# Reordering the pair units and the last head group of an adaLN attention and ternary FFN kernel

## The chip, the cores and the metric

One core of a Trainium2 chip runs the whole kernel. The metric is device time in microseconds of one launch, the median of several runs. TensorE (PE) does the matrix products, VectorE (DVE), ScalarE (ACT) and GpSimd (POOL) the elementwise work, and SyncE (SP) issues nearly all DMAs. The engines run their own instruction streams and meet only at semaphores.

## The reference

```python
def ada_block(x, c, ...):                      # x (8,128,256), c (8,256)
    shift1, scale1, gate1, shift2, scale2, gate2 = split(c @ ada_w + ada_b, 6)
    x1 = ln(x) * (1 + scale1) + shift1
    q, k, v = x1 @ qkv_w + qkv_b               # 16 heads of 128
    attn = softmax(q @ k.T * 128**-0.5) @ v
    x = x + gate1 * (attn @ out_w + out_b)
    x2 = ln(x) * (1 + scale2) + shift2
    return x + gate2 * (gelu(x2 @ ffn_w1 + ffn_b1) @ ffn_w2 + ffn_b2)

def ternary_ffn(x):                            # weights rounded to -s, 0, +s in groups of 64
    h = relu(x @ ternary(W_fc).T) ** 2
    return rms_norm(h) @ ternary(W_proj).T

y = ada_block(x, cond);  out = y + ternary_ffn(y)
```

## The kernel before, in words

Every engine's stream is written out by hand; no scheduler moves anything. All 1024 tokens stay in SBUF, in two halves ("quads") of 512 tokens (4 sequences). Float32 products are made of three products of rounded parts: a value is split into a high part `..._hi` (ACT, a copy) and a low part `..._lo` (the rest, by POOL or DVE), and `split_mm` adds hi*hi, hi*lo and lo*hi (lines 1192 to 1194, one row of 512 columns each).

Attention runs in 32 units: 4 groups G of 4 heads, and in each group j = 0 to 7 (head j mod 4, quad j // 4). The unit i = 8G + j holds, on PE: `scores` of i (bank BS), `transpose_p` of i-1, `pv` of i-1 (bank BO), `out_half` twice (the output product) of i-2. On DVE it holds `o_lo_part` of i-2, the row maxima `negmax`, `probT` (the copy of the transposed probabilities), and the reciprocals `rinv`. ACT does the exponentials and `o_hi_part` of i-1. POOL multiplies the probabilities by `rinv` (`normalise`, line 379), which `transpose_p` waits for.

Into these units PE also takes the projections of the next heads. A **pair unit** (j = 4, 0, 1, 2 in the loop over G; 12 executions in all) makes q and k of both quads from seven products p1 to p7, in Strassen's manner. They share a bank and need copies between them: p1, then a copy, p6 (`pair_p6`), then ACT's copy `u2` (line 543), p7, then ACT's copy `u3` (line 530), p4. p5 and p3 go into another bank. A **value unit** (j = 3, 5, 6, 7) makes v. The loop (`Fori`, line 1478) runs three times, from j = 2 to the j = 1 of the next group.

The last group's units j = 2 to 7 are written out (`last_unit` on PE, `unit(..., last=True)` elsewhere). They have no pair products; in them lie, besides, the split of the FFN's weights (`w1_hi`, `w1_lo`, `w2_hi`, `w2_lo` in four parts each), the last quarter of the ternary weights (`ternary_scale` and `ternary_compare` on DVE make `t_scale`, `t_thr`, `t_up`, `t_dn`; `ternary_signs` and `ternary_values` on POOL follow), and the way into the FFN for quad 0: `gate_y(0)` on DVE (line 922, two products of yT by the gate), PE's `transpose_y`, `add_residual` (xr), `stats_of(2)` (four BN_STATS, four aggregations), `rstd_of(2)` on POOL, `normalise(2)` on DVE (line 807, four instructions), `transpose_x(2)` on PE, and `modulate(2)` on ACT and DVE, which ends with the parts `x_hi` and `x_lo` for `first_ffn1`. In the last unit POOL's `w2_lo_part(3)` also waits for `normalise(2)` (`xn_done`).

In the texts below unit 6 and unit 7 are the j = 6 and j = 7 of the last group; `pv(5)` is the `pv` of its j = 5, and so on.

Of the kernel before, what the change touches and what calls it, by code (L numbers as in the profile page):

```python
# [27 lines left out]
NG = H // HG  # L28
# [29 lines left out]
def adaln_block(nc, x, cond, ada_w, ada_b, qkv_w, qkv_b, out_w, out_b, ffn_w1, ffn_b1, ffn_w2, ffn_b2,  # L58
                w_fc, w_proj, out):
    ctx = ExitStack()  # L60
    with ctx:
# [175 lines left out]
        W1_AT = {2: 0, 3: 1, 4: 2, 5: 3}  # L237

# [96 lines left out]
        def _(pool):  # L335
# [71 lines left out]
            def unit(G, j, last=False):  # L407
# [10 lines left out]
                if j == 2:  # L418
                    if last:
                        w2_lo_part(0)  # L420
                        w2_lo_part(1)
                    wo_lo_part(1, 2 * G + 2)
                if last:
                    if j == 3:
                        ternary_signs(G)
                    if j == 4:
                        ternary_values(G)
                    if j in W1_AT:
                        w1_lo_part(W1_AT[j])
                    if j == 6:  # L430
                        w2_lo_part(2)
                        rstd_of(2)
                    if j == 7:
                        pool.wait_ge(xn_done, 3)
                        w2_lo_part(3)
# [43 lines left out]
        def _(act):  # L479
# [97 lines left out]
            def w1_hi_part(n):  # L577
                act.wait_ge(w1_in, 16)
                hi_part(w1_hi[:, n * TQ:(n + 1) * TQ], raw_w1[:, n * TQ:(n + 1) * TQ], w1_h)

# [3 lines left out]

            def cast_ternary(loaded):
                act.wait_ge(tern_in, loaded)
                nc.scalar.activation(t_bf[:, :], t_raw[:, :, :].rearrange("p a b -> p (a b)"), ACT.Copy).then_inc(t_cast, 1)
# [5 lines left out]
            def unit(G, j, last=False):  # L593
# [14 lines left out]
                if last and j == 2:  # L608
                    keep_k0(HG - 1, 7)
                    w2_hi_part(0)  # L610
                    w2_hi_part(1)
# [5 lines left out]
                if last and j == 5:  # L617
                    w1_hi_part(W1_AT[j])
                if last and j == 6:
                    w2_hi_part(2)  # L620
# [10 lines left out]
                if j == 1:  # L631
                    wo_hi_part(0, 16 * G + 16)
                    cast_ternary(32 * G + 32)
                if j == 2:
                    wo_hi_part(1, 16 * G + 16)
                    if not last:
                        wqk_hi_part(0, 32 * G + 64)
                if last:
                    if j in W1_AT and j != 5:
                        w1_hi_part(W1_AT[j])  # L640

# [32 lines left out]
            cast_ternary(32)  # L674
# [6 lines left out]
            modulate(2, SHIFT2, SCALE2, bank[0:2])  # L681
            keep_p(NU - 1)

            act.wait_ge(half_set, 1)
            nc.scalar.activation(scratch[:, :], neg_half[:, :], ACT.Gelu)
            w2_hi_part(3)
# [16 lines left out]
            for c in range(NC):  # L703
                ffn1_gelu(0, c)
                if c == 0:
                    o_hi_part(NG - 1, UG - 1)
# [72 lines left out]
        def _(dve):  # L779
# [4 lines left out]
            def stats_of(e, src):  # L784
# [901 lines left out]
```

## Time and profile before

| | us |
|---|---|
| median of 3 runs (352.85 to 352.89) | 352.88 |
| the profiled execution | 352.85 |
| its span in the profile | 351.0 |
| PE busy | 342.3 (98%) |
| DVE, ACT, POOL busy | 222.3, 220.4, 149.2 |

The profiled execution's own time is 1.85 us above its span, for what lies around it. A row of the timeline gives the start, the duration, the engine, the line and the operation, written tile first. PE's durations are modelled and overlap: three 128x512 products in a row start 0.23 us apart, although each is shown with 0.39 us. So what PE loses is read from the distance between starts, and only large gaps are shown as idle.

### The profile page before, as it was taken

Reading aid. Unit: us, or ns where it says so; the run is one execution under the profiler, and the core shown is the slowest. Engines: PE = TensorE matmul, PEld = TensorE weight load, DVE = VectorE, ACT = ScalarE, POOL = GpSimd, SP = SyncE. Lnnn points to the kernel's source line nnn. Section 1 sums busy time; section 2 is a strip of 40 time slices with the busy share of each in tenths; the row PEclk is TensorE's granted clock in tenths of the full one; section 3 lists DMA queues with packets and bytes.
Section 4 is the critical chain, followed back from the end, with each engine's and each line's share of the span. In section 5 each row is a group of like instructions: output and inputs, shape, how many; then the busy total and the mean of one; then the engine's idle time right before and its main releaser. Section 6 shows DMA issues by size and latency. Waiting matters only on the chain.

```text
span 351.0 us, 5897 instructions
## 1 busy us (share of the span) xinstructions
PE 342.3 (98%) x1962; PEld 293.3 (84%) x1962; DVE 222.3 (63%) x387; ACT 220.4 (63%) x560; POOL 149.2 (43%) x138
## 2 busy tenths in 40 slices
PE   8899999999999999999999999999989999999995
PEld 7788888889888888888888988888878888789884
DVE  5876756654555664546465444694866876577796
ACT  2673566667566656757665675766488546875593
POOL 2571329736544955634684573588321100000000
PEclk9999999999999999999999999999999999999999
DMA  6953003200300320030210011010000000000002
GB/s 175 360 190 119 3 0 120 62 1 3 119 2 2 118 60 0 0 119 0 63 56 0 0 45 75 0 60 3 0 3 0 0 2 0 2 0 1 0 33 90
DMA packets 12322, 16.53 MB, mean 47 GB/s; under 512 B 704, under 2 KB 8976, under 8 KB 12304
## 3 DMA queue, kind: packets, MB, share of 16 engines
q1 hardware_dynamic: 12160, 16.17, 14.1%
q8 instruction: 10, 0.16, 0.2%
q10 hardware_dynamic: 144, 0.13, 0.1%
q14 instruction: 8, 0.07, 0.1%
HBM read 15.25 MB, written 1.05 MB: 46 GB/s over the span
## 4 chain that ended last, share of the span: by engine, by line
PE 65%; issue 20%; DVE 9%; ACT 2%; POOL 1%; DMA 1%; POOLq 0%; ACTq 0%; DVEq 0%
PE bank L1192 15%; PE bank L1194 14%; PE bank L1193 14%; PE bank L1276 8%; PE bank L1259 7%; PE bank L1265 3%; ACT prob L559 1%; DVE o_lo L912 1%; DMA xt<-in_x_dram 1%; PE bank L1392 1%; DVE stats L787 1%; DVE negmax L976 1%; DVE xr L964 1%; ACT o_hi L520 1%; POOL rstd L374 1%
## 5 line engine op out<-in xcount | busy, mean ns | idle before, releaser
L379 POOL TENSOR_TENSOR prob<-prob,rinv 128x512 f32<-128x512 f32 x32 | 37.2, 1161 | 58.5 <-DVE rinv L991 58.1
L559 ACT ACTIVATE prob<-bank,negmax 128x128 f32<-128x128 f32 x128 | 45.5, 366 | 23.9 <-DVE negmax L976 23.9
L1276 PEld LDWEIGHTS bank<-probT,vals 128*128 128x128 f32 x256 | 33.2, 191 | 4.3 <-issue 1.4
L520 ACT ACTIVATE o_hi<-bank,bias 128x512 fp32r<-128x512 f32 x32 | 21.9, 684 | 23.3 <-PE bank L1276 23.3
L1276 PE MATMUL bank<-probT,vals 128*128 128x128 f32 x256 | 34.1, 276 | 0.4 <-ACT vals L525 0.2
L912 DVE SCALAR_TENSOR_TENSOR o_lo<-bank,bias,o_hi 128x512 fp32r<-128x512 f32 x32 | 23.8, 745 | 16.1 <-ACT o_hi L520 16.1
L476 POOL TENSOR_TENSOR xr<-raw_qk,xt 128x256 f32<-128x256 f32 x1 | 0.7, 723 | 68.7 <-ACT raw_qk L774 68.7
L345 POOL TENSOR_TENSOR wqk_lo<-raw_qk,wqk_hi 128x512 fp32r<-128x512 f32 x16 | 21.2, 1326 | 19.6 <-ACT wqk_hi L481 16.5
L976 DVE TENSOR_REDUCE negmax<-bank 128x4 f32<-128x512 f32 x32 | 21.8, 682 | 9.2 <-PE bank L1259 9.2
L1192 PE MATMUL bank<-o_hi,wo_hi 128*128 128x512 f32 x64 | 25.3, 396 | 1.1 <-DVE o_lo L912 1.1
L1192 PE MATMUL bank<-wv_hi,x_hi 128*128 128x512 f32 x62 | 26.0, 420 | 0.0
L559 ACT ACTIVATION_READ_ACCUMULATOR prob<-bank,negmax 128x1 f32 x128 | 26.0, 203 | 0.0
L1194 PE MATMUL bank<-o_hi,wo_lo 128*128 128x512 f32 x64 | 25.0, 390 | 0.0
L1193 PE MATMUL bank<-o_lo,wo_hi 128*128 128x512 f32 x64 | 24.9, 389 | 0.0
L991 DVE RECIPROCAL rinv<-rowsum 128x4 f32<-128x4 f32 x32 | 5.7, 178 | 29.8 <-ACT prob L559 29.8
L1194 PE MATMUL bank<-wv_hi,x_lo 128*128 128x512 f32 x62 | 24.4, 393 | 0.0
L1193 PE MATMUL bank<-wv_lo,x_hi 128*128 128x512 f32 x62 | 24.2, 391 | 0.0
L1192 PE MATMUL bank<-x_hi,wqk_hi 128*128 128x512 f32 x54 | 24.0, 444 | 0.0
L853 DVE TENSOR_TENSOR hid_lo<-hbuf,hid_hi 128x512 fp32r<-128x512 f32 x24 | 16.3, 685 | 10.3 <-ACT hid_hi L481 10.3
L525 ACT ACTIVATE vals<-bank 128x512 f32<-128x512 f32 x32 | 19.1, 603 | 4.5 <-PE bank L1194 3.4
L1194 PE MATMUL bank<-x_hi,wqk_lo 128*128 128x512 f32 x54 | 21.3, 394 | 0.0
L1193 PE MATMUL bank<-x_lo,wqk_hi 128*128 128x512 f32 x54 | 21.1, 391 | 0.0
(211 smaller groups left out, 976.8 us busy)
## 6 DMA issues: line engine op xcount, KB each, us to landing
raw_qk<-in_L_cond_qkv_w_dram SPq DMA_DIRECT2D x6, 512.0 KB, 4.5
raw_v<-in_L_cond_qkv_w_dram SPq DMA_DIRECT2D x4, 512.0 KB, 4.1
raw_o<-in_L_cond_out_w_dram SPq DMA_DIRECT2D x4, 512.0 KB, 3.6
xt<-in_x_dram SPq DMA_DIRECT2D x2, 512.0 KB, 4.4
xr<-in_L_cond_ada_w_dram SPq DMA_DIRECT2D x1, 1024.0 KB, 9.3
raw_w<-in_L_cond_ffn_w_dram SPq DMA_DIRECT2D x2, 512.0 KB, 7.3
t_raw<-in_L_ffn_W_fc_dram SPq DMA_DIRECT2D x4, 256.0 KB, 3.7
t_raw<-in_L_ffn_W_proj_dram SPq DMA_DIRECT2D x4, 256.0 KB, 3.8
```

Source lines behind the costliest of these rows:

```text
L345: nc.gpsimd.tensor_tensor(lo, raw, hi.bitcast(F32), ALU.subtract).then_inc(lo_sem, 1)
L379: nc.gpsimd.tensor_tensor(e, e, rinv[:, j % 2, :].unsqueeze(2).broadcast_to([P, SQ, P]), ALU.mult).then_inc(norm_done, 1)
L520: nc.scalar.activation(hi, psum, ACT.Identity, bias=bias[:, bass.ds(at, 1)]).then_inc(hi_sem, 1)
L525: nc.scalar.activation(vals[:, b, :], bank[src][:, :], ACT.Copy).then_inc(v_done, 1)
L559: e = nc.scalar.activation(prob[:, j % 2, s, :], bank[BS][:, s * P:(s + 1) * P], ACT.Exp, bias=negmax[:, j % 2, s:s + 1], accum_out=rowsum ...
L912: nc.vector.scalar_tensor_tensor(out=lo[:, :], in0=bank[BO][:, :], scalar=bias[:, bass.ds(HG * G + VB + j % HG, 1)], in1=hi[:, :].bitcast( ...
L976: nc.vector.tensor_reduce(negmax[:, j % 2, :], bank[BS][:, :].rearrange("p (s t) -> p s t", s=SQ), axis=AX.X, op=ALU.max, negate=True).the ...
L1192: nc.tensor.matmul(dst, ah, bh, start=start and n == 0, stop=False, skip_group_check=True)
L1193: nc.tensor.matmul(dst, ah, bl, start=False, stop=False, skip_group_check=True)
L1194: m = nc.tensor.matmul(dst, al, bh, start=False, stop=stop and n == len(terms) - 1, skip_group_check=True)
L1259: m = nc.tensor.matmul(bank[BS][:, t], q[:, t], k[:, t], start=True, stop=True)
L1276: m = nc.tensor.matmul(bank[BO][:, s * P:(s + 1) * P], vals[:, b, h], probT[:, s, :], start=True, stop=True)
```

## The change

It makes five moves.

- In each pair unit PE's order after p6 was `pv`, p7, p5, first output half, p4; it becomes p5, first output half, p7, `pv`, p4.
- ACT's cast of the ternary weights (`t_bf`) moves from j = 1 to j = 2 of each group.
- In the last group POOL's and ACT's parts of w2 go from unit 2 to units 3, 4, 6 and 7. `ternary_signs` goes from unit 3 to unit 5, `ternary_values` from unit 4 to unit 7, and DVE's `ternary_scale` from the end of unit 2 to the middle of unit 3. ACT's `w1_hi` part 3 goes behind `o_hi` of its unit.
- In unit 7 DVE makes the last two of the four statistics, and `normalise(2)` goes behind `rinv`. POOL's wait for `xn_done` is dropped. PE's `transpose_x(2)` goes behind `transpose_xr` and `transpose_p(7)`.
- Behind unit 7, `pv(7)`, `o_hi(7)` and `o_lo(7)` go ahead of the first FFN product, and the table load of Gelu and `keep_p(7)` ahead of `modulate(2)`.

```diff
@@ -235,6 +235,7 @@
...
         W1_AT = {2: 0, 3: 1, 4: 2, 5: 3}
+        W2_AT = {3: 0, 4: 1, 6: 2, 7: 3}
...
@@ -416,23 +417,18 @@
...
                 if j == 2:
-                    if last:
-                        w2_lo_part(0)
-                        w2_lo_part(1)
                     wo_lo_part(1, 2 * G + 2)
                 if last:
-                    if j == 3:
-                        ternary_signs(G)
-                    if j == 4:
-                        ternary_values(G)
                     if j in W1_AT:
                         w1_lo_part(W1_AT[j])
+                    if j == 5:
+                        ternary_signs(G)
                     if j == 6:
-                        w2_lo_part(2)
                         rstd_of(2)
                     if j == 7:
-                        pool.wait_ge(xn_done, 3)
-                        w2_lo_part(3)
+                        ternary_values(G)
+                    for n in {3: (0,), 4: (1,), 7: (2, 3)}.get(j, ()):
+                        w2_lo_part(n)
                     return
...
@@ -607,17 +595,11 @@
...
                     keep_k0(HG - 1, 7)
-                    w2_hi_part(0)
-                    w2_hi_part(1)
                 if pair_unit:
...
                     keep_v(b, v_count(G, b), src)
-                if last and j == 5:
-                    w1_hi_part(W1_AT[j])
-                if last and j == 6:
-                    w2_hi_part(2)
                 o_hi_part(*before(G, j))
...
@@ -630,14 +612,19 @@
...
                     wo_hi_part(0, 16 * G + 16)
-                    cast_ternary(32 * G + 32)
                 if j == 2:
...
                         wqk_hi_part(0, 32 * G + 64)
+                    act.wait_ge(tern_in, 32 * NG if last else 32 * G + 32)
+                    nc.scalar.activation(t_bf[:, :], t_raw[:, :, :].rearrange("p a b -> p (a b)"), ACT.Copy).then_inc(t_cast, 1)
                 if last:
-                    if j in W1_AT and j != 5:
-                        w1_hi_part(W1_AT[j])
+                    if j in W1_AT:
+                        act.wait_ge(w1_in, 16)
+                        s = slice(W1_AT[j] * TQ, (W1_AT[j] + 1) * TQ)
+                        hi_part(w1_hi[:, s], raw_w1[:, s], w1_h)
+                    if j in W2_AT and j != UG - 1:
+                        w2_hi_part(W2_AT[j])
...
@@ -671,18 +658,17 @@
...
             wo_hi_part(0, 16)
-            cast_ternary(32)
             with act.Fori(0, NG - 1) as G:
...
-            modulate(2, SHIFT2, SCALE2, bank[0:2])
-            keep_p(NU - 1)
-
             act.wait_ge(half_set, 1)
             nc.scalar.activation(scratch[:, :], neg_half[:, :], ACT.Gelu)
+            keep_p(NU - 1)
+            modulate(2, SHIFT2, SCALE2, bank[0:2])
+            o_hi_part(NG - 1, UG - 1)
             w2_hi_part(3)
...
@@ -702,8 +688,6 @@
...
                 ffn1_gelu(0, c)
-                if c == 0:
-                    o_hi_part(NG - 1, UG - 1)
                 if c == 1:
...
@@ -781,10 +765,12 @@
...
-            def stats_of(e, src):
+            def stats_of(e, src, seqs=range(SQ)):
                 quad = e % NQ
-                for s in range(SQ):
+                for s in seqs:
                     m = nc.vector.bn_stats(stats[:, e * SQ + s, :], src[:, quad * SQ + s, :])
+                if SQ - 1 not in seqs:
+                    return
                 m.then_inc(st_done, 1)
...
@@ -979,14 +965,14 @@
...
                     gate_y(0)
+                if last and j == UG - 1:
+                    stats_of(2, xr, range(2, SQ))
                 if last and j == 3:
-                    ternary_compare(G, 1)
+                    ternary_scale(G, free=True)
                 if first:
...
                     pair_q0(*pair_head(G, j))
-                if last and j == UG - 1:
-                    normalise(2, xr)
                 dve.wait_ge(exp_done, i + 1)
...
@@ -999,14 +985,16 @@
...
                     dve.wait_ge(xr_done, 1)
-                    stats_of(2, xr)
+                    stats_of(2, xr, range(2))
+                if last and j == UG - 1:
+                    normalise(2, xr)
                 if j == 5:
...
                     accumulate(i - 2, G - 1, 1)
-                if j == (2 if last else 3):
-                    ternary_scale(G, free=last)
                 if j == 3 and not last:
+                    ternary_scale(G)
+                if j == 3:
                     ternary_compare(G, 1)
...
@@ -1048,7 +1036,9 @@
...
                 unit(NG - 1, j, last=True)
-            modulate(2, SHIFT2, SCALE2, bank[0:2], between=lambda: o_lo_part(NG - 1, UG - 2))
+            o_lo_part(NG - 1, UG - 2)
+            modulate(2, SHIFT2, SCALE2, bank[0:2])
+            o_lo_part(NG - 1, UG - 1)
...
@@ -1082,8 +1072,6 @@
...
                 h_lo_part(0, c)
-                if c == 0:
-                    o_lo_part(NG - 1, UG - 1)
                 if c == 1:
...
@@ -1307,10 +1295,10 @@
...
                 pair_p6(g, a)
-                pv(*before(G, j, 1))
-                pair_p7(g, a)
                 pair_p5(g, a)
                 out_half(*before(G, j, 2), 0)
+                pair_p7(g, a)
+                pv(*before(G, j, 1))
                 pair_p4(g, a)
...
@@ -1367,10 +1355,10 @@
...
                 if j == UG - 1:
-                    transpose_x(2, bank[0:2])
                     pe.wait_ge(exp_done, NU)
...
                     transpose_p(i, j % 2)
+                    transpose_x(2, bank[0:2])
...
@@ -1501,6 +1489,7 @@
...
             out_product(NG - 1, UG - 2)
+            pv(NG - 1, UG - 1)
...
@@ -1561,7 +1550,6 @@
...
                     first_ffn1()
-                    pv(NG - 1, UG - 1)
                 if c == 2:
...
```

PE, in a pair unit, from the last products of p6 (bank0 is BQ, bank4 BO, bank5 the second quad's, bank6 and bank7 the output's). Before:

```order
L1194 MATMUL bank0<-w1_hi,w2_lo 128x512
L1273 REGISTER_ALU [waits p_done]
L1276 MATMUL bank4<-probT,vals_51 128x128 [waits v_done]
L1276 MATMUL bank4<-probT,vals_51 128x128 x3
L1192 MATMUL bank0<-w1_hi,w2_hi 128x512 [waits u2_cp]
L1193 MATMUL bank0<-w1_lo,w2_hi 128x512
L1194 MATMUL bank0<-w1_hi,w2_lo 128x512
L1192 MATMUL bank5<-w1_hi,w2_hi 128x512 [waits k1_done,q1_done]
```

PE, in the same unit, from p7 on, in the changed kernel:

```order
L1180 MATMUL bank0<-w1_hi,w2_hi 128x512 [waits u2_cp]
L1181 MATMUL bank0<-w1_lo,w2_hi 128x512
L1182 MATMUL bank0<-w1_hi,w2_lo 128x512
L1261 REGISTER_ALU [waits p_done]
L1264 MATMUL bank4<-probT,vals_51 128x128 [waits v_done]
L1264 MATMUL bank4<-probT,vals_51 128x128 x3
L1180 MATMUL bank0<-w1_hi,wqk_hi 128x512 [waits u3_cp]
```

Between `pv` and the product that needs a copy there stood p7 with `u2_cp`; now it is p4 with `u3_cp`.

POOL, from the normalisation of unit 5 to the end of unit 7 (line 379 is the normalisation, 384 the signs, 389 the values, 345 a low part). Before:

```order
L379 TENSOR_TENSOR prob<-prob,rinv 128x512 [waits rinv_done]
L345 TENSOR_TENSOR w1_lo<-raw_qk,w1_hi 128x512 [waits w1_h]
L379 TENSOR_TENSOR prob<-prob,rinv 128x512 [waits rinv_done]
L345 TENSOR_TENSOR w2_lo<-raw_w2,w2_hi 128x512 [waits w2_h]
L370 TENSOR_SCALAR var_eps<-mv 128x4 [waits mv_done]
L374 TENSOR_TENSOR rstd<-var_eps,neg_half 128x4 [waits ve_done]
L379 TENSOR_TENSOR prob<-prob,rinv 128x512 [waits rinv_done]
L345 TENSOR_TENSOR w2_lo<-raw_w2,w2_hi 128x512 [waits w2_h,xn_done]
```

POOL, the same stretch in the changed kernel:

```order
L380 TENSOR_TENSOR prob<-prob,rinv 128x512 [waits rinv_done]
L346 TENSOR_TENSOR w1_lo<-raw_qk,w1_hi 128x512 [waits w1_h]
L385 TENSOR_TENSOR t_up<-t_up,t_dn 128x1024 [waits t_cmp]
L380 TENSOR_TENSOR prob<-prob,rinv 128x512 [waits rinv_done]
L371 TENSOR_SCALAR var_eps<-mv 128x4 [waits mv_done]
L375 TENSOR_TENSOR rstd<-var_eps,neg_half 128x4 [waits ve_done]
L380 TENSOR_TENSOR prob<-prob,rinv 128x512 [waits rinv_done]
L390 TENSOR_TENSOR t_w<-t_up,t_scale 128x1024 [waits t_q]
L346 TENSOR_TENSOR w2_lo<-raw_w2,w2_hi 128x512 [waits w2_h] x2
```

The signs now stand between `w1_lo` part 3 and the normalisation of unit 6, the values and two w2 parts behind that of unit 7, and the wait for `xn_done` is gone.

DVE, from the statistics of unit 6 to the end of unit 7. Before:

```order
L787 BN_STATS stats<-xr 128x6 [waits xr_done]
L787 BN_STATS stats<-xr 128x6 x3
L791 BN_AGGR mv<-stats 128x2 [waits st_done]
L791 BN_AGGR mv<-stats 128x2 x3
L912 SCALAR_TENSOR_TENSOR o2_lo<-bank4,bias,o2_hi 128x512 [waits o_h]
L976 TENSOR_REDUCE negmax<-bank3 128x4 [waits s_mm]
L807 TENSOR_SCALAR raw_qk<-xr,mv,rstd 128x256 [waits xt_done,w1_l,rstd_done,mv_done]
L807 TENSOR_SCALAR raw_qk<-xr,mv,rstd 128x256 x3
L991 RECIPROCAL rinv<-rowsum 128x4 [waits exp_done]
```

DVE, the same stretch in the changed kernel:

```order
L771 BN_STATS stats<-xr 128x6 [waits xr_done]
L771 BN_STATS stats<-xr 128x6
L898 SCALAR_TENSOR_TENSOR o2_lo<-bank4,bias,o2_hi 128x512 [waits o_h]
L962 TENSOR_REDUCE negmax<-bank3 128x4 [waits s_mm]
L771 BN_STATS stats<-xr 128x6 x2
L777 BN_AGGR mv<-stats 128x2 [waits st_done]
L777 BN_AGGR mv<-stats 128x2 x3
L977 RECIPROCAL rinv<-rowsum 128x4 [waits exp_done]
L793 TENSOR_SCALAR raw_qk<-xr,mv,rstd 128x256 [waits xt_done,w1_l,rstd_done,mv_done]
L793 TENSOR_SCALAR raw_qk<-xr,mv,rstd 128x256 x3
```

The aggregation, from which POOL makes `rstd`, moved from ahead of `o2_lo` to behind the maxima, and the four instructions of `normalise(2)` (into raw_qk) from ahead of `rinv` to behind it.

## Rows read from the trace of the kernel before

**Rows 1.** The page's busy times and PE's clock in 40 slices, and PE's longest waits.
```profile
PE 342.3 (98%) x1962; PEld 293.3 (84%) x1962; DVE 222.3 (63%) x387; ACT 220.4 (63%) x560; POOL 149.2 (43%) x138
...
PEclk9999999999999999999999999999999999999999
...
PE bank L1192 <- DVE o_lo L912: 1.1, 2, 0.8
```

**Rows 2.** Timeline of PE, one pair unit: start, duration, line, operation, count.
```profile
97.30 1.06 PE L1276 MATMUL bank<-probT,vals 128*128 128x128 f32 x8
98.21 0.50 PE L1192 MATMUL bank<-w_hi 128*128 128x512 f32 x1
...
98.79 0.39 PE L1194 MATMUL bank<-w_hi,w_lo 128*128 128x512 f32 x1
```

**Rows 3.** Timeline of ACT, the same pair unit: the copies u2 and u3.
```profile
97.56 0.60 ACT L543 ACTIVATE xfull<-bank 128x512 f32<-128x512 f32 x1 [0.53 <-PE bank L1194]
...
99.36 0.69 ACT L530 ACTIVATE u<-bank,kbias 128x512 f32<-128x512 f32 x1 [0.50 <-PE bank L1194]
```

**Rows 4.** Timeline of PE behind unit 7: pv(7), then an FFN product that waits for nothing.
```profile
263.47 1.05 PE L1276 MATMUL bank<-probT,vals 128*128 128x128 f32 x8
264.28 0.48 PE L1192 MATMUL bank<-x_hi,w_hi 128*128 128x512 f32 x1
```

**Rows 5.** By tile, least/median/most ns: DVE's x_lo near 24 us, POOL's w_lo near 228 us.
```profile
L842 DVE TENSOR_TENSOR x_lo<-xfull,x_hi x2: 692/1232/1773, 24.4 to 25.0; 128x512 fp32r<-128x512 f32 x2
...
L345 POOL TENSOR_TENSOR w_lo<-raw_w,w_hi x2: 1267/1274/1281, 227.8 to 229.0; 128x512 fp32r<-128x512 f32 x2
```

**Rows 6.** Timeline of POOL: a low part beside x_lo, signs, a normalisation, values.
```profile
24.45 1.81 POOL L345 TENSOR_TENSOR wqk_lo<-raw_qk,wqk_hi 128x512 fp32r<-128x512 f32 x1
...
234.06 1.93 POOL L379 TENSOR_TENSOR prob<-prob,rinv 128x512 f32<-128x512 f32 x1 [1.25 <-DVE rinv L991]
235.95 2.14 POOL L384 TENSOR_TENSOR t_up<-t_up,t_dn 128x1024 bf16<-128x1024 bf16 x1
...
240.31 1.89 POOL L389 TENSOR_TENSOR t_w<-t_up,t_scale 128x1024 bf16<-128x1024 bf16 x1
```

**Rows 7.** Timeline of PE, unit 4: scores, then the transposes that wait for POOL.
```profile
234.85 1.06 PE L1259 MATMUL bank<-k1T,q1T 128*128 128x128 f32 x8
236.04 0.66 PE L1265 MATMUL bank<-ident,prob 128*128 128x128 f32 x4
```

**Rows 8.** Timelines of ACT and DVE in unit 6, and of PE at pv(5).
```profile
245.93 0.69 ACT L520 ACTIVATE o_hi<-bank,bias 128x512 fp32r<-128x512 f32 x1 [0.85 <-PE bank L1276]
...
247.91 1.28 DVE L922 TENSOR_TENSOR yT<-yT,ada 128x512 f32<-128x512 f32 x2
249.57 0.18 DVE L991 RECIPROCAL rinv<-rowsum 128x4 f32<-128x4 f32 x1 [0.38 <-ACT prob L559]
...
252.28 1.40 DVE L787 BATCH_NORM_STATS2 stats<-xr 128x6 f32<-128x256 f32 x4
253.71 0.38 DVE L791 BATCH_NORM_AGGREGATE mv<-stats 128x2 f32<-128x6 f32 x4
...
252.30 1.16 PE L1276 MATMUL bank<-probT,vals 128*128 128x128 f32 x8
```

**Rows 9.** Timelines of DVE and POOL in unit 7.
```profile
254.94 0.68 DVE L976 TENSOR_REDUCE negmax<-bank 128x4 f32<-128x512 f32 x1
255.57 1.38 DVE L807 TENSOR_SCALAR raw_qk<-xr,mv,rstd 128x256 f32<-128x256 f32 x4
...
254.46 1.02 POOL L374 TENSOR_TENSOR rstd<-var_eps,neg_half 128x4 f32<-128x4 f32 x1
257.45 1.04 POOL L379 TENSOR_TENSOR prob<-prob,rinv 128x512 f32<-128x512 f32 x1 [1.97 <-DVE rinv L991]
```

**Rows 10.** Timelines of PE and DVE: transpose_x(2), and the last x_lo.
```profile
257.46 1.04 PE L1413 MATMUL bank<-ident,raw_qk 128*128 128x128 f32 x8
...
260.81 1.29 DVE L842 TENSOR_TENSOR x_lo<-xfull,x_hi 128x512 fp32r<-128x512 f32 x2 [0.25 <-ACT x_hi L481]
```

More of the change, by code:

```diff
@@ L575, in copy_xrT @@
                 m.then_inc(xrT_done, 1)
-            def w1_hi_part(n):
-                act.wait_ge(w1_in, 16)
-                hi_part(w1_hi[:, n * TQ:(n + 1) * TQ], raw_w1[:, n * TQ:(n + 1) * TQ], w1_h)
             def w2_hi_part(n):
@@ L583, in w2_hi_part @@
                 hi_part(w2_hi[:, n * TQ:(n + 1) * TQ], raw_w2[:, n % 2 * TQ:(n % 2 + 1) * TQ], w2_h)
-            def cast_ternary(loaded):
-                act.wait_ge(tern_in, loaded)
-                nc.scalar.activation(t_bf[:, :], t_raw[:, :, :].rearrange("p a b -> p (a b)"), ACT.Copy).then_inc(t_cast, 1)
             def keep_p(i):
```

## The prediction

> **What bounds the kernel now.** The page's first part shows PE busy for 98% of the span, all other engines for less than two thirds, and its second part a granted clock at full speed in every slice [rows 1]. So there is no slow engine to relieve. The time is PE's work plus the moments in which its next instruction lacks an input, and each of them, anywhere, is paid in full. The view of waits names few: the largest group is 1.1 us, two waits for `o_lo` [rows 1], both in the last group. Then I read PE's timeline for distances between starts, since the modelled ends hide small gaps, and beside it the timelines of the engine that is waited for. The reader is to see three things: how closely a copy on ACT follows PE in a pair unit, what happens when DVE and POOL work on SBUF at once, and the chain at the end that leads into the FFN. An absolute bound on the good side follows too: PE idles for 351.0 - 342.3 = 8.7 us in all, the start of the kernel included.
>
> **Pair units (12 executions).** Before, `pv` starts at 97.30 and p7 0.91 later, at 98.21 [rows 2]. p7 waits for the copy u2: that starts at 97.56, takes 0.60, ends at 98.16, and p7 follows 0.05 later [rows 3]. Behind a `pv` without such a wait a product follows after 0.81 [rows 4], so u2 costs 0.10 a unit at present, at most. The change puts p5 and an output half, six products 0.23 apart, over u2, and leaves only `pv` over u3. u3 starts 0.57 after the start of p7's last product (98.79 to 99.36) and takes 0.69 [rows 2, 3], and 0.05 for the signal: 1.31, of which 0.23 is that product itself. p4 thus starts 1.08 after the end of p7, where `pv` with a wait behind it took 0.91: a loss of 0.17 a unit. The first wide product behind small ones comes slower, but one such change stands in the unit either way. The twelve units give 2.0; in a few of them PE already waits a little ahead of `pv`, which the move covers, so I take **+1.8**. Bounds: -1.2 (12 x 0.10, if u3 were in time) to +2.2. What follows in the unit isn't late: u3's reader on DVE has p4 and an output half in front of p3, and `o_hi` slips only behind `pv`, ahead of the next unit.
>
> **The cast to j = 2, and the w2 parts.** Nothing. ACT's cast lies between the copies of unit 2 and the exponentials of unit 3, which wait for the maxima; the w2 parts go to places where ACT or POOL waits for PE. The second half of w2 is then loaded later, two units ahead of its first reader in unit 6. SP has nothing else queued behind it than the output.
>
> **The port between DVE and POOL.** Two rows show that they exclude each other on some forms. At 24.4 DVE makes x_lo twice, from two SBUF operands: 0.69 us the first time, 1.77 the second [rows 5]. POOL's low part, which began at 24.45, took 1.81 instead of its usual 1.27 [rows 5, 6]. Both fit one reading: POOL waited until DVE's first instruction ended at 25.12, then ran to 26.26, while DVE's second, although begun at 25.0, stood until then and ended 0.5 later. So at the seam between two DVE instructions the waiting engine gets in. Likewise the normalisation at 234.06 took 1.93, that at 257.45 took 1.04 [rows 6, 9]. Reads from PSUM don't show this.
>
> **Unit 3 and 4.** With the scale computed in unit 3 and `rinv` ahead of both comparisons, the normalisation of unit 3 queues behind one comparison, not behind the last, and gets in at the seam. PE's transposes there start at 236.04, 1.19 behind the scores at 234.85 [rows 7]; a block of that form takes 0.8 [rows 4], 0.9 with a wait behind it [rows 2]. **-0.3** (between 0 and -0.3, or +0.6 if the seam isn't given).
>
> **Unit 6, the signs.** ACT's `w1_hi` part 3 now stands behind `o_hi(4)`, which ends at 245.93 + 0.69 = 246.6 [rows 8]; a copy of 0.6 ends at 247.2. POOL's `w1_lo` part 3 follows, 1.27 to 248.5 [rows 5], and then the signs, ready and 2.14 long [rows 6]. DVE's two `gate_y` instructions, SBUF on both sides, begin at 247.91 [rows 8], in the middle of it. By the x_lo pattern the first ends near 249.1, the signs get in at the seam and run to 251.1, and the second gate ends near 251.6. `rinv`, before at 249.57, comes at 251.55. From `rinv` to the end of `add_residual` DVE needs 252.28 - 249.57 = 2.7 [rows 8], and `pv(5)` waits for just that (`xr_done`), at 252.30 [rows 8]. It comes **+2.0** later. If DVE kept the port over both gates, nothing would be lost: 0 is the other end.
>
> **Unit 7, counted from pv(5) = X** (before: X = 252.30). The maxima start at X + 2.64 and take 0.68 [rows 9]; now two statistics (0.70) and the aggregation (0.4) [rows 8] follow, so the variance is there at X + 4.4. POOL's `rstd` began 0.37 behind the aggregation's end (254.09 to 254.46) and took 1.02 [rows 8, 9]: it ends at X + 5.75, before at X + 3.2. Only then comes POOL's normalisation of unit 7, to X + 6.8, and `normalise(2)`, four instructions in 1.38 [rows 9], SBUF to SBUF. They alternate with POOL, which always has the next one waiting now that the guard `xn_done` is gone: one of them, the values (1.89 [rows 6]) to X + 8.8, one more, `w2_lo` part 2 (1.27) to X + 10.2, then the last two, X + 10.8. Part 3 can't come in, since its `w2_hi` lies behind the modulation on ACT. PE, with `transpose_xr` and `transpose_p(7)` done, waits until then for `transpose_x(2)`. From that instruction's start to the end of the last x_lo it is 262.10 - 257.46 = 4.64 [rows 10]; the output product and `pv(7)` fit into it, and one product closes `first_ffn1`. So the second FFN product starts at X + 10.85 + 4.64 + 0.3 = X + 15.8, before at 264.28 = X + 12.0 [rows 4]. **+3.8.** If DVE kept the port for its four, the last would end at X + 8.05: +1.05, the other end. Even with no exclusion at all, `rstd` being late costs about 0.3.
>
> Behind that point the order is the old one, PE-bound again. Putting `pv(7)` ahead takes nothing, since it only fills what x_hi leaves open.
>
> **Sum**: 1.8 - 0.3 + 2.0 + 3.8 = +7.3. Against the profiled execution's 352.85 that is 360.1; its time stands 0.03 below the median of 352.88.
>
> **The rivals.**
>
> *DVE keeps the port across `normalise(2)` only*, whose instructions have no semaphore between them. For it: the x_lo pair has one. Against: the second x_lo had already begun. 1.8 - 0.3 + 2.0 + 1.05 = +4.6: 357.4.
>
> *DVE keeps it everywhere*, `gate_y` too: 1.8 + 0 + 0.1 + 1.05, about +2.8: 355.6. What speaks for it is only that one pair of rows carries the rule.
>
> *The signs come late or early enough to miss the gates*, with the seams in unit 7 as forecast: 1.8 - 0.3 + 3.8 = +5.3: 358.1. It takes a shift of 0.6 us.
>
> *The clock falls.* In the forecast PE stands still for 3.6 us ahead of `transpose_x(2)`, longer than anywhere before. If it fell from 2.4 to 1.2 GHz, the 4.6 us of work behind would take up to twice as long, less what waits for x anyway: some +1 to +4, say 362.5. No row is at the lower level: the clock is full in all 40 slices, through shorter waits [rows 1]. The Trainium skill (TensorE: Matmul & The Clock Gate, "Part 1: The HAM clock gate") says that an array that has been idle goes back to half rate.
>
> *Faster*: u3 is in time. If its copy were launched 0.3 us earlier behind p7 than the 0.57 of the row, as it might with nothing ahead of it on ACT, the twelve units would each win the 0.10 that u2 costs: -1.2. With the port harmless at `gate_y` and in unit 7 the rest is about -0.3 + 0.3, and the time 351.7. It decides at 0.81 us from p7's end. Against it: u3 had nothing ahead of it before either, the exponentials having ended half a microsecond earlier.
>
> **How the numbers follow.** Forecast (full alternation) 0.40; only the signs collide 0.20; neither 0.14; only unit 7 0.08; the clock falls 0.07; a net within 0.2% 0.06 (p4 barely late and the port kept); faster 0.05. 0.2%, or 0.7 us, is about what a measurement of this kernel can tell from no change. The range runs from 355.0, just below the case in which DVE keeps the port, to 361.8. It leaves out the two good cases, most of the clock's and the edges of the others, some 0.18. Slower has 0.89, same 0.06, faster 0.05.
>
> **What would show it.** Pair units: p4 starting 0.05 behind u3's end and 1.08 behind p7's, twelve times. Unit 6: the second `gate_y` with 2 us or more, ending behind POOL's signs, and `pv(5)` later than before by about 2 us beyond what the loop adds. Unit 7: `normalise(2)` spread over 4 us with the values and w2_lo in between, and a gap of 3 to 4 us ahead of `transpose_x(2)`. The prediction is wrong in its largest terms if either pair of DVE instructions runs through while POOL waits, and in its sign if p4 doesn't wait.

## The result, and the profile after

| | before | after |
|---|---|---|
| median of the runs, us | 352.88 (352.85 to 352.90) | 360.96 (360.05 to 361.19) |
| ratio, with its 95% interval | | 1.0224 (1.0206 to 1.0242) |
| the profiled execution, us | 352.85 | 361.12 |

The changed kernel is 2.2% slower, 8.1 us by the medians, where the forecast was 360.1. The page of the changed kernel gives the same work as [rows 1] in a longer span, 359.3 us, and its second part one slice in which the clock isn't full. PE's 3.2 us more of busy time are not more products (the count of 1962 is the same). Most of them are short waits that the modelled ends hide: the kernel of x1 below, whose clock stays full, has 2.5 of them.

```profile
PE 345.5 (96%) x1962; PEld 294.5 (82%) x1962; DVE 227.0 (63%) x387; ACT 221.8 (62%) x560; POOL 149.7 (42%) x138
...
PEclk9999999999999999999999999999989999999999
```

The view of PE's waits (who waits, for what; us in total, times, longest) has two new groups at its head. They are the transposes of the normalised x and those of y behind `gate_y`:

```profile
PE bank L1401 <- DVE raw_qk L793: 3.0, 1, 3.0
PE bank L1474 <- DVE yT L908: 1.8, 1, 1.8
```

Both are in the last group, and so is a third new one, 0.7 us of `transpose_p(7)` waiting for POOL's normalisation. The loop's loss is in no row of this view, since it is twelve small ones. So I compare starts of the same PE instruction in both traces, at four places down the program:

| PE instruction | before | after | lost since the row above | forecast |
|---|---|---|---|---|
| scores of unit 3, last group | 228.50 | 230.60 | 2.10 | 1.8 |
| scores of unit 5 | 240.19 | 241.95 | -0.34 | -0.3 |
| `pv(5)` | 252.30 | 255.98 | 1.92 | 2.0 |
| second FFN product | 264.28 | 272.64 | 4.68 | 3.8 |

The sum is 8.36, and the time of the profiled execution is 8.27 longer. Behind the last row less than 0.1 is won.

**The pair unit**, timeline of PE and ACT (start, us, engine, line, operation), against [rows 2, 3]:

```profile
99.68 0.39 PE L1182 MATMUL bank<-w_hi,w_lo 128*128 128x512 f32 x1
99.91 1.05 PE L1264 MATMUL bank<-probT,vals 128*128 128x128 f32 x8
...
100.99 0.50 PE L1180 MATMUL bank<-w_hi,wqk_hi 128*128 128x512 f32 x1
```
```profile
100.25 0.69 ACT L526 ACTIVATE u<-bank,kbias 128x512 f32<-128x512 f32 x1 [0.84 <-PE bank L1182]
```

u3 starts 0.57 after p7's last product and ends at 100.94; p4 follows at 100.99, 0.05 behind it and 1.08 behind `pv`'s start. The copy is waited for as u2 was, only longer.

**Unit 4**: the transposes start 0.89 behind the scores, before 1.19 [rows 7]. POOL's normalisation of unit 3 gets in at the seam between the two comparisons: it stands until the first ends near 236.4, and the second, begun at 236.32, takes 2.06 instead of the first one's 1.23 (PE, then POOL and DVE).

```profile
236.96 1.06 PE L1247 MATMUL bank<-k1T,q1T 128*128 128x128 f32 x8
237.85 0.60 PE L1253 MATMUL bank<-ident,prob 128*128 128x128 f32 x4
```
```profile
235.31 2.00 POOL L380 TENSOR_TENSOR prob<-prob,rinv 128x512 f32<-128x512 f32 x1 [0.40 <-DVE rinv L977]
236.32 2.06 DVE L943 SCALAR_TENSOR_TENSOR t_dn<-t_bf,t_thr 128x1024 bf16<-128x1024 bf16 x1
```

**Unit 6**, timeline of POOL, DVE and PE. The last line is from the view of tiles, in which the three numbers are the shortest, median and longest of one in ns:

```profile
249.67 3.68 DVE L908 TENSOR_TENSOR yT<-yT,ada 128x512 f32<-128x512 f32 x2
250.22 2.57 POOL L385 TENSOR_TENSOR t_up<-t_up,t_dn 128x1024 bf16<-128x1024 bf16 x1
...
253.26 0.17 DVE L977 RECIPROCAL rinv<-rowsum 128x4 f32<-128x4 f32 x1
...
253.49 1.06 PE L1474 MATMUL bank<-ident,yT 128*128 128x128 f32 x8 [1.83 <-DVE yT L908]
...
255.98 1.16 PE L1264 MATMUL bank<-probT,vals 128*128 128x128 f32 x8
```
```profile
L908 DVE TENSOR_TENSOR yT<-yT,ada x2: 1143/1876/2610, 249.7 to 250.7; 128x512 f32<-128x512 f32 x2
```

The two products of `gate_y` took 1.28 together before [rows 8]. Now the first ends at 250.8, the signs, which had stood since 250.22, run until 252.79, and the second, though begun at 250.7, ends at 253.35.

**Unit 7**, timeline of POOL and DVE, then the tile's row and PE:

```profile
260.74 1.02 POOL L375 TENSOR_TENSOR rstd<-var_eps,neg_half 128x4 f32<-128x4 f32 x1
261.73 1.04 POOL L380 TENSOR_TENSOR prob<-prob,rinv 128x512 f32<-128x512 f32 x1
...
262.73 1.94 POOL L390 TENSOR_TENSOR t_w<-t_up,t_scale 128x1024 bf16<-128x1024 bf16 x1
...
264.63 1.30 POOL L346 TENSOR_TENSOR w_lo<-raw_w,w_hi 128x512 fp32r<-128x512 f32 x1
```
```profile
L793 DVE TENSOR_SCALAR raw_qk<-xr,mv,rstd x4: 400/1206/1978, 261.9 to 266.0; 128x256 f32<-128x256 f32 x4
```
```profile
266.46 1.37 PE L1401 MATMUL bank<-ident,raw_qk 128*128 128x128 f32 x8 [2.98 <-DVE raw_qk L793]
...
268.91 0.63 PE L1180 MATMUL bank<-o_hi,wo_hi 128*128 128x512 f32 x1
...
272.64 0.39 PE L1180 MATMUL bank<-x_hi,w_hi 128*128 128x512 f32 x1
```

Four instructions that took 1.38 before [rows 9] are spread from 261.9 to 266.4, with POOL's in between: the second began at 262.8 and stood for the values, the third for `w2_lo` part 2. The transposes start 10.48 us behind `pv(5)` (forecast 10.85). What follows was forecast at 4.9 to the second FFN product and took 6.18. The windows (us from start; length, then busy time and count of PE, PE's weight loads, DVE, ACT and POOL; granted clock; DMA share; GB/s) show why:

```profile
266.50:267.00 0.50, 0.50 (x5) 0.50 (x6) 0.50 (x1) 0.00 (x0) 0.00 (x0) 1.00 0.00 0
267.00:267.50 0.50, 0.50 (x7) 0.50 (x4) 0.07 (x1) 0.00 (x0) 0.00 (x0) 0.64 0.00 0
267.50:268.00 0.50, 0.50 (x3) 0.46 (x2) 0.13 (x1) 0.13 (x1) 0.00 (x0) 0.50 0.00 0
...
270.00:270.50 0.50, 0.50 (x3) 0.40 (x3) 0.36 (x1) 0.50 (x2) 0.00 (x0) 0.50 0.00 0
270.50:271.00 0.50, 0.50 (x6) 0.50 (x6) 0.50 (x2) 0.06 (x1) 0.00 (x0) 0.95 0.00 0
```

The granted clock is 1.00 (2.4 GHz) through the wait and for some 0.6 us behind it. It is 0.50 (1.2 GHz) from about 267.1 to 270.5, and full again after. At the lower level the output products are shown with 0.63 us instead of 0.39, and start 0.43 apart instead of 0.23.

### The profile page after: what moved, and what is told of

It is laid out like the page before. It is cut to its first block, busy times and chain, and to the rows that moved or that the text cites. A ratio compares the mean times of both kernels' runs of the same rounds, so it can differ in the third digit from the quotient of the medians.

```text
span 359.3 us, 5896 instructions
## 1 busy us (share of the span) xinstructions
PE 345.5 (96%) x1962; PEld 294.5 (82%) x1962; DVE 227.0 (63%) x387; ACT 221.8 (62%) x560; POOL 149.7 (42%) x138
## 3 DMA queue, kind: packets, MB, share of 16 engines
HBM read 15.25 MB, written 1.05 MB: 45 GB/s over the span
## 4 chain that ended last, share of the span: by engine, by line
PE 68%; issue 20%; DVE 7%; ACT 2%; POOL 1%; DMA 1%; POOLq 0%; ACTq 0%; DVEq 0%
PE bank L1180 16%; PE bank L1182 15%; PE bank L1181 15%; PE bank L1264 8%; PE bank L1247 7%; PE bank L1253 3%; DVE yT L908 1%; DVE raw_qk L793 1%; DMA xt<-in_x_dram 1%; DVE stats L771 1%; PE bank L1380 1%; POOL rstd L375 1%; DVE o_lo L898 1%; PE bank L1401 1%; ACT o_hi L516 1%
```

## The experiments

"Before" and "after" are the kernels above. x1, x8 to x11 are edits of the first, x2 to x7 of the second. The ratios are to the kernel before, run on the same chip.

### x1: the pair order alone

```diff
                 pair_p6(g, a)
-                pv(*before(G, j, 1))
-                pair_p7(g, a)
                 pair_p5(g, a)
                 out_half(*before(G, j, 2), 0)
+                pair_p7(g, a)
+                pv(*before(G, j, 1))
                 pair_p4(g, a)
```

> The kernel before with the new order in the pair units alone. Theory (p4 stands 0.17 to 0.2 us in each of 12 units until u3 is copied): 352.9 + 2.1 = 355.0 us, p4 starting 1.08 to 1.09 behind pv in every unit and 0.05 behind the end of u3. Rival (p7 freed of its wait for u2 pays for it, the loss in the changed kernel's loop comes from something else that was moved, such as the cast): 352.9 or below.

Measured: 355.06 (354.96 to 355.12) beside 352.95, ratio 1.0059 (1.0042 to 1.0076). The loss is 2.11, or 0.176 for each of twelve units. PE's timeline has the same picture as after, p4 1.09 behind `pv`:

```profile
99.91 1.05 PE L1276 MATMUL bank<-probT,vals 128*128 128x128 f32 x8
...
101.00 0.50 PE L1192 MATMUL bank<-w_hi,wqk_hi 128*128 128x512 f32 x1
```

### x2: the change without the pair order

```diff
                 pair_p6(g, a)
-                pair_p5(g, a)
-                out_half(*before(G, j, 2), 0)
-                pair_p7(g, a)
                 pv(*before(G, j, 1))
+                pair_p7(g, a)
+                pair_p5(g, a)
+                out_half(*before(G, j, 2), 0)
                 pair_p4(g, a)
```

> The changed kernel with the old order in the pair units. Theory: the same 2.1 us come back, 361.0 - 2.1 = 358.9, and the last group keeps all its waits (1.8 ahead of the transposes of y, 3 ahead of transpose_x(2)). Rival (the terms are not additive, the last group would wait anyway for POOL or DVE): under 1 us comes back.

Measured: 358.98 (358.81 to 360.23), ratio 1.0181 (1.0162 to 1.0201). The same step gives 1.98 back, from the other side, and the trace keeps both waits of the last group, 3.0 and 1.8. So the pair order's part is the same with and without the other moves.

### x3: the signs behind unit 6's normalisation

```diff
-                    if j == 5:
-                        ternary_signs(G)
                     if j == 6:
+                        ternary_signs(G)
                         rstd_of(2)
```

> The changed kernel with ternary_signs of the last group behind the normalisation of unit 6. Theory (the signs got the port between the two gate instructions): gate_y(0) takes some 1.5 to 1.8 us instead of 3.7, pv(5) comes 1.9 us earlier, time 361.0 - 1.9 = 359.1. Rival (the gates are slow for another reason, w1_lo part 3 above all): less than 0.5 us comes back.

Measured: 359.20 (359.15 to 360.47), ratio 1.0188 (1.0169 to 1.0208), 1.76 less than after. The tile's row and PE's timeline:

```profile
L907 DVE TENSOR_TENSOR yT<-yT,ada x2: 679/912/1144, 249.7 to 250.7; 128x512 f32<-128x512 f32 x2
```
```profile
251.54 1.06 PE L1473 MATMUL bank<-ident,yT 128*128 128x128 f32 x8
```

The second gate takes 0.68 and the transposes of y start 1.95 earlier, with no wait. The first gate still shows 1144 ns: it stands behind `w1_lo` part 3, which POOL had begun at 248.95. That is a smaller loss of the same kind, which stays.

### x4: the values behind `normalise(2)`

```diff
                     if j == 7:
+                        pool.wait_ge(xn_done, 3)
                         ternary_values(G)
```

> The changed kernel with POOL waiting for normalise(2) ahead of ternary_values, as the kernel before did ahead of w2_lo part 3. Theory: normalise(2) runs through in 1.4 us behind POOL's normalisation, transpose_x(2) starts about 2.3 us earlier, and the wait ahead of it is so short (near 1 us) that the clock stays full, which gives another 1.3: 361.0 - 3.6 = 357.4. If the clock falls for another reason than that wait: 358.7. If the exclusion is not the cause of the 4.6 us: 361.

Measured: 357.45 (357.44 to 357.53), ratio 1.0127 (1.011 to 1.0144). The four instructions, and PE behind them:

```profile
L794 DVE TENSOR_SCALAR raw_qk<-xr,mv,rstd x4: 399/400/1067, 261.9 to 263.5; 128x256 f32<-128x256 f32 x4
```
```profile
263.98 1.09 PE L1402 MATMUL bank<-ident,raw_qk 128*128 128x128 f32 x8 [0.46 <-DVE raw_qk L794]
```

Only the first still shares the port, with `normalise` of unit 7. The transposes come 2.48 earlier than after. The time falls by 3.51: the granted clock stays at 1.00 in every window here, so the rest, 1.03, is put down to the clock, which x5 tests. A wait for `xn_done`, such as the change dropped, keeps POOL out.

### x5: the clock held up

DVE and POOL stay as they are, so x comes as late as before, and PE is given transposes to do in the first 2.8 us of its wait. Their output is overwritten unread.

```diff
                     transpose_p(i, j % 2)
+                    for _ in range(24):
+                        nc.tensor.transpose(bank[0][:, 0:P], ident[:, :], ident[:, :])
                     transpose_x(2, bank[0:2])
```

> The changed kernel with 24 transposes of the identity into bank 0 ahead of transpose_x(2); they fill some 2.6 of the 3.6 us in which PE stood still, and no one reads them. Theory (the slow stretch behind the wait is the clock, and the wait brought it down): the granted clock stays full, the products behind are 0.23 us apart instead of 0.43, and 361.0 - 1.3 = 359.7. Rival (those products are slow for another reason, such as ACT's reads of the same banks): 361.0.

Measured: 360.02 (359.97 to 360.12), ratio 1.0204 (1.0189 to 1.022).

```profile
263.30 2.78 PE L1362 MATMUL bank<-ident 128*128 128x128 f32 x24
266.47 1.09 PE L1403 MATMUL bank<-ident,raw_qk 128*128 128x128 f32 x8 [0.38 <-DVE raw_qk L793]
...
271.55 0.40 PE L1180 MATMUL bank<-x_hi,w_hi 128*128 128x512 f32 x1
```

The transposes of x start where they did in the changed kernel (266.47, there 266.46), but the second FFN product follows after 5.08 instead of 6.18, and the clock is 1.00 in all windows. This isolates the clock: 1.10 us in the trace, 0.94 by the medians. The intervals of the two ratios overlap, so it is the trace that carries this, with x4, where the same 1.10 is the difference between 3.58 won at the second FFN product and 2.48 at the transposes.

### x6: `gate_y` as one instruction

```diff
-                for c in range(KD):
-                    y = yT[:, c, cols(quad)].rearrange("p (s t) -> p s t", s=SQ)
-                    m = nc.vector.tensor_tensor(y, y, seq_scale(GATE1 + c, quad), ALU.mult)
-                m.then_inc(gated, 1)
+                y = yT[:, :, cols(quad)].rearrange("p k (s t) -> p k s t", s=SQ)
+                g = ada[:, GATE1:GATE1 + KD, quad * SQ:(quad + 1) * SQ].unsqueeze(3).broadcast_to([P, KD, SQ, P])
+                nc.vector.tensor_tensor(y, y, g, ALU.mult).then_inc(gated, 1)
```

> The changed kernel with gate_y as one instruction of 128x1024 in place of two of 128x512. Theory (the signs get in at the seam between the two): without a seam the gate ends 1.2 us behind w1_lo part 3, the signs queue behind it, pv(5) comes 1.9 us earlier, and the time is 359.1. Rival (whoever is on POOL slows DVE as long as it runs, seam or not): the gate takes as long as both did, 361.0.

Measured: 359.64 as a median, of four executions at 358.23, 359.07, 360.20 and 360.29; ratio 1.0199 (1.0183 to 1.0214). The timeline of DVE and POOL:

```profile
249.75 1.68 DVE L908 TENSOR_TENSOR yT<-yT,ada 128x1024 f32<-128x1024 f32 x1
250.31 3.12 POOL L385 TENSOR_TENSOR t_up<-t_up,t_dn 128x1024 bf16<-128x1024 bf16 x1
251.41 0.18 DVE L976 RECIPROCAL rinv<-rowsum 128x4 f32<-128x4 f32 x1
```

The same elements, the same signs at the same moment: without a seam POOL stands until DVE is done, and `rinv` comes at 251.41 instead of 253.26. So it is the seam that lets POOL in. The time didn't fall by as much in three of the four executions; their mean clocks say why. The profiled one was the one at 358.23, and it kept the full clock through the same wait of PE:

```profile
262.00:264.00 2.00, 0.00 (x0) 0.00 (x0) 2.00 (x2) 0.27 (x1) 2.00 (x2) 1.00 0.00 0
264.00:266.00 2.00, 1.37 (x10) 1.31 (x11) 1.47 (x4) 0.24 (x1) 0.10 (x1) 1.00 0.00 0
266.00:268.00 2.00, 2.00 (x13) 1.61 (x11) 1.13 (x4) 1.97 (x6) 0.00 (x0) 1.00 0.00 0
```

The mean clocks of the four were 0.998, 0.994, 0.987 and 0.986, in the order of their times. So a fall costs some 0.85 or 2 us here, and whether it comes differs from execution to execution. Only the first of the four has a trace. The changed kernel seems to have it too: its fastest execution, 360.05 at a mean clock of 0.998, is what x5 gives with the clock held up, and the other four lie between 360.92 and 361.19 at 0.994 or 0.995.

### x7: all three together

The pair order as in x2, the signs as in x3, the guard as in x4:

```diff
-                pair_p5(g, a)
...
-                pair_p7(g, a)
                 pv(*before(G, j, 1))
+                pair_p7(g, a)
...
-                    if j == 5:
-                        ternary_signs(G)
                     if j == 6:
+                        ternary_signs(G)
...
+                        pool.wait_ge(xn_done, 3)
                         ternary_values(G)
```

> The changed kernel with the old pair units, the signs behind the normalisation of unit 6 and the guard ahead of the values. Theory (three separate terms that add up): 361.0 - 2.1 - 1.9 - 3.6 = 353.4, with what is left over the kernel before being the late rstd and transposes in unit 7 less the 0.3 of unit 4. If they overlap: above 354.5.

Measured: 353.44 (353.35 to 353.55) beside 352.83, ratio 1.0017 (1.0008 to 1.0026). Taken singly the three gave back 1.98, 1.76 and 3.51, in sum 7.25; together 7.52. What remains of the change costs 0.6. Its trace places it, though no run tries it apart: the gain of 0.34 in unit 4 is there, and from `pv(5)` (251.77) to the second FFN product (264.82) it takes 13.05, before 11.98. In these 1.07 PE waits 0.64 for POOL's normalisation and 0.46 for `normalise(2)`, both behind the late `rstd`. The forecast had said +1.05 for a DVE that keeps the port here.

### x8: the tail, in the kernel before

The last group's comparisons move behind `rinv` (the part of the change that gained), and `o_lo(6)`, the 0.8 us wait of [rows 1], is made ahead of the modulation.

```diff
-                if last and j == 3:
-                    ternary_compare(G, 1)
...
-                if j == 3 and not last:
+                if j == 3:
                     ternary_compare(G, 1)
...
-            modulate(2, SHIFT2, SCALE2, bank[0:2], between=lambda: o_lo_part(NG - 1, UG - 2))
+            o_lo_part(NG - 1, UG - 2)
+            modulate(2, SHIFT2, SCALE2, bank[0:2])
```

> The kernel before with two edits: both ternary comparisons of the last group behind rinv (0.3 us less ahead of the transposes in unit 4), and o_lo(6) ahead of the modulation on DVE, so that the output product of unit 6 starts near 259.8 instead of 260.6 and fills the time in which x_hi is made. Theory: 352.9 - 0.3 - 1.0 = 351.6. Rival (first_ffn1 is held by x_hi and x_lo alone, and the output product earlier only moves the gap): 352.6.

Measured: 351.96 (351.87 to 352.10) beside 352.83, ratio 0.9976 (0.9966 to 0.9985). It is 0.87 us faster than the kernel before. In its trace the transposes of unit 4 start 0.90 behind the scores, so the comparisons behind `rinv` are enough for that gain. PE's timeline:

```profile
262.94 0.47 PE L1191 MATMUL bank<-x_hi,w_hi 128*128 128x512 f32 x1
...
265.56 0.39 PE L1193 MATMUL bank<-x_hi,w_lo 128*128 128x512 f32 x1
266.09 0.50 PE L1191 MATMUL bank<-o_hi,wo_hi 128*128 128x512 f32 x1
```

The second FFN product starts 1.34 earlier than in [rows 4], yet 0.4 less arrives at the end. Most of that is the output product of unit 7, which starts 0.53 behind the product before it, not 0.23, since it now waits for `o_lo(7)`.

### x9: `o_hi(7)` and `o_lo(7)` earlier as well

```diff
             w2_hi_part(3)
+            o_hi_part(NG - 1, UG - 1)
...
                 ffn1_gelu(0, c)
-                if c == 0:
-                    o_hi_part(NG - 1, UG - 1)
...
+                if c == 0:
+                    o_lo_part(NG - 1, UG - 1)
                 h_lo_part(0, c)
-                if c == 0:
-                    o_lo_part(NG - 1, UG - 1)
```

> x8_tail with o_hi(7) right behind w2_hi part 3 on ACT and o_lo(7) ahead of the first hid_lo on DVE. In x8_tail the second FFN product started 1.34 us earlier than in the kernel before, but the end came only 0.9 earlier: the output product of unit 7 then waits for o_lo(7). Theory: that wait (0.3 us) goes, 351.96 - 0.35 = 351.6. Rival (the first Gelu, now 0.6 later on ACT, holds the fourth FFN product instead): 352.0.

Measured: 351.93 (351.84 to 352.26) beside 352.98, ratio 0.9971 (0.996 to 0.9982). No more than x8: the wait moved to the third FFN product, which starts 0.43 behind the product before it. The first Gelu must leave its bank, and `o_hi(7)` now stands ahead of that Gelu (ACT and PE in the timeline):

```profile
263.71 0.68 ACT L520 ACTIVATE o_hi<-bank,bias 128x512 fp32r<-128x512 f32 x1
264.28 0.68 ACT L694 ACTIVATE hbuf<-bank,bias 128x512 f32<-128x512 f32 x1
```
```profile
265.02 0.50 PE L1190 MATMUL bank<-x_hi,w_hi 128*128 128x512 f32 x1
```

### x10: p5 ahead of `pv`, p7 behind it

This asks whether the 0.10 that u2 costs can be had while u3 keeps part of its cover.

```diff
                 pair_p6(g, a)
+                pair_p5(g, a)
                 pv(*before(G, j, 1))
                 pair_p7(g, a)
-                pair_p5(g, a)
                 out_half(*before(G, j, 2), 0)
                 pair_p4(g, a)
```

> The kernel before with p5 ahead of pv in the pair unit: p6, p5, pv, p7, output half, p4. u2 is then long done when p7 comes. If u2 cost 0.10 a unit, p7 follows pv after 0.81; if the 0.91 was PE's own (a wait to be read behind small products), it still follows after 0.91. Behind p7 only one output half (0.68) covers u3, which takes 1.08, so p4 waits 0.4 a unit: 352.9 + 12 x 0.4 = 357.7, or 356.5 with the 0.10 won.

Measured: 357.79 (357.76 to 357.80) beside 352.98, ratio 1.0136 (1.012 to 1.0151), and PE's timeline:

```profile
99.30 1.05 PE L1276 MATMUL bank<-probT,vals 128*128 128x128 f32 x8
100.11 0.48 PE L1192 MATMUL bank<-w_hi 128*128 128x512 f32 x1
...
101.34 0.39 PE L1194 MATMUL bank<-o_hi,wo_lo 128*128 128x512 f32 x1
101.97 0.50 PE L1192 MATMUL bank<-w_hi,wqk_hi 128*128 128x512 f32 x1 [0.24 <-ACT u L530]
```

p7 does follow `pv` after 0.81, so u2's wait is gone and 0.10 is won, with another 0.03 since p7's second product follows its first after 0.31 and not 0.34. But only three products stand over u3, and p4 starts 0.63 behind the last of them instead of 0.23. Its own first product, behind a wait, is 0.34 ahead of the next one in the trace, not 0.23. That makes 0.40 + 0.11 lost against 0.13 won, or 4.6 for twelve units; measured are 4.81. The order before was the best of the three: `pv` over u2, six products over u3.

### x11: `w2_hi` part 3 behind the third Gelu

```diff
             nc.scalar.activation(scratch[:, :], neg_half[:, :], ACT.Gelu)
-            w2_hi_part(3)
             o_hi_part(NG - 1, UG - 1)
...
                 ffn1_gelu(0, c)
+                if c == 2:
+                    w2_hi_part(3)
```

> x9_tail2 with w2_hi part 3 moved from ahead of the first Gelu to behind the third on ACT. In x9_tail2 the output product no longer waited, but the third FFN product stood 0.2 us until the first Gelu was done. Theory: with 0.6 less ahead of it the Gelu is in time, both gaps go, 351.95 - 0.3 = 351.6. Rival (w2_hi part 3 there makes a later Gelu late, the gap only moves on): 351.95.

Measured: 353.23 (353.15 to 353.54) beside 352.96, ratio 1.001 (1.0 to 1.0019), so 1.3 us slower than x9 from which it differs in this move alone. Neither theory expected that. DVE, POOL and PE in the timeline:

```profile
269.16 2.39 DVE L922 TENSOR_TENSOR yT<-yT,ada 128x512 f32<-128x512 f32 x2
269.39 1.61 POOL L345 TENSOR_TENSOR w_lo<-raw_w,w_hi 128x512 fp32r<-128x512 f32 x1 [11.21 <-ACT w_hi L481]
...
272.99 0.50 PE L1191 MATMUL bank<-x_hi,w_hi 128*128 128x512 f32 x1 [0.23 <-ACT hbuf L693]
```

The later `w2_lo` part 3 meets `gate_y(1)`: the same seam, a third time. The pair of gates takes 2.39 instead of 1.29 in x9, the low parts behind it come late, and PE waits for the Gelu that waited for them. From the second FFN product to the one behind the first ternary transposes PE takes 12.36 us, in x9 11.76. Another 0.7 is lost behind that, most of it where `transpose_xr` of quad 1 waits for a cast on DVE (0.44 in the view of waits). There POOL's `rstd` began 0.7 later than in x9 and took 1.41 instead of 1.01; this second part wasn't tried apart.

## Why the prediction came out as it did

The time, 360.96, lies in the range and 0.9 above the forecast. By its steps:

- **Pair units: mechanism right, size a little small.** p4 starts 0.05 behind u3's end and 1.08 behind p7's end, as forecast. The working gave 12 x 0.17 = 2.0, and I took 1.8 because some units already waited ahead of `pv`. Nothing of that shows: 2.10 after, 2.11 in x1, so the term is 0.3 too small. The rival "faster" rested on the 0.10 of u2. That is real (x10), but u3 started 0.57 behind p7 and not 0.3 sooner, as the row before had shown.
- **Cast: nothing, as forecast.** The change loses 2.10 up to unit 3 of the last group with the moved cast, and x1 without it 2.16 at the same row. The w2 parts were not tried apart; what shows of them is `w2_lo` part 2 among the four instructions of unit 7, where the forecast counts it.
- **Unit 4: -0.34, forecast -0.3.**
- **Unit 6: right.** Forecast 2.0, measured 1.92. x3 took the collision away and x6 the seam, and `rinv` came earlier by 1.94 and 1.85. The rivals in which DVE keeps the port from one instruction to the next fall with the changed kernel's own trace, and x6 shows that DVE keeps it within one.
- **Unit 7: right up to the transposes.** They came at 10.48 behind `pv(5)`, forecast 10.85. `rstd` ends at X + 5.78 and POOL's normalisation at X + 6.79, forecast 5.75 and 6.8, so the 0.37 is in the alternation, whose pieces took less than their full lengths added up.
- **The step that failed is the one behind them: "the clock falls" was a rival, with 0.07, and the sum held the full clock.** It fell in the profiled execution and, by their times and mean clocks, in three of the other four. From the transposes to the second FFN product the forecast has 4.9; x5 at full clock has 5.08, and the changed kernel 6.18. The clock is thus 1.1 of the 8.3 us. The rival's price was "+1 to +4, say 362.5"; it measured at the low end. The lower level lasted 3.4 us, and part of what it stretched lay beside the modulation's work for x. I argued that no row showed the lower level, but no row showed a wait of 3 us either; that absence was no reason for 0.07. The Trainium skill (TensorE: Matmul & The Clock Gate, "Part 1: The HAM clock gate") says that an idle array goes back to half rate, and by that rule the trace agrees: granted 0.50 behind the wait. In x6's trace the clock stayed at 1.00 behind a wait of 2.99, so the fall isn't certain.

In numbers: 0.3 (loop) - 0.04 - 0.08 - 0.37 + 0.14 (full-clock stretch) + 1.1 (clock) = 1.05 above the forecast sum of 7.3, and 8.36 were measured. Without the clock the forecast would have stood 0.1 from x5's 360.02, though by luck: an error of +0.3 in the loop stands against one of -0.3 in the last group.

Two smaller slips of the working changed nothing in the forecast. The largest group of PE's waits before was not the 1.1 us for `o_lo` but 1.5 us for `ident` at the start of the kernel, and 1.1 us for `x_hi` stood beside it. The terms of the rival in which DVE keeps the port everywhere add up to 2.95, not 2.8, which is 355.8.

## What to carry to other kernels

A copy between two products is paid by what stands over it, so before you reorder, write down for each copy the time from the start of the last product ahead of it to its reader (here 1.14 us for u2, 1.31 for u3), and what passes in the new order (1.04 us with only `pv` between, 1.61 with six products). Where DVE and POOL share an SBUF port, look at which POOL instruction is ready when DVE passes from one instruction to the next: a semaphore wait on one engine may be what keeps it out of the other's way, and one DVE instruction in place of two closes the seam. A new wait of PE of 3 us can have a second price behind it, the clock's.

## What the runs showed of the hardware

- **The port changed hands at every seam looked at here.** A POOL instruction that waits gets in between two DVE instructions although the second has begun: gates of 1143 and 2610 ns around the signs, `normalise(2)` in four pieces of 400 to 1978 ns, the second comparison of unit 4 in 2.06 us, the gates of x11. Within one instruction it doesn't: 1.68 us in x6 with the signs standing beside it, against 3.68. The Trainium skill (SBUF — State Buffer, "Who interferes with whom") has the shared port pair as an exclusive lock. Of DVE's 2-port modes it says that whoever issues first has the pair for the whole instruction and the other blocks; x6 agrees, with a product of two SBUF tiles: the gate stood from 249.75, the signs from 250.31, and the gate ended first.
- **The clock after the same wait isn't the same in every execution.** x6 ran at 358.23, 359.07, 360.20 and 360.29, and x2 and x3 each have three executions within 0.2 and one some 1.3 above. The clock also falls to 0.50 in the traces of x2 and x3, which aren't those slowest ones, so the higher times go with a mean clock of 0.987 where 0.995 is a fall already. In the changed kernel's trace the fall comes 0.6 us after the wait has ended, not in it; in those of x2 and x3 0.3 and 1.0 us after.
- **A product behind a wait costs a bit more than the wait**: p4's first is 0.34 ahead of its second, in x10 too, where it follows wide products; products in a row are 0.23 apart. Behind small products without a wait (x10's p7) it is 0.31.
